# The second dense step in f32r parts, and the adjacency turned inside the lin stage

### What is the reference?

```python
h1 = _layer_norm(x + attn_out, g1, be1)
ff = jax.nn.relu(h1 @ W1 + b1) @ W2 + b2            # 512 -> 1024 -> 512: "ff1" and "ff2"
x  = x + _layer_norm(h1 + ff, g2, be2)              # "x1"
h  = jnp.maximum(_layernorm(x, axis=-1), 0.0)       # "h2", turned to "hT2"
x2 = _prelu(h @ lin_W.T + lin_b, lin_a)             # "lin"
agg = jax.ops.segment_sum(x2[src], dst, num_segments=n)
h  = x2 + agg                                       # "agg0": one product with (adjacency + 1)
...                                                 # c1_0, c2_0, batch norm, a second such round, two more layers
# in the last layer: w[r] = sum over 30 bases of att[r, b] * basis[b], twice: the "units" below
```

### Which lines change?

- ff2 runs on f32r parts: 96 products of three kinds (hi*hi, hi*lo, lo*hi) in place of 32 in f32. ACT writes the rounded relu output of ff1 (ff1_hi) ahead of the f32 one, DVE the remainder (ff1_lo), and both engines split the weights f2a and f2b.
- The semaphore "ff1", which frees ff1's banks and lets ff2 start, is now raised by DVE behind ff1_lo.
- f2b lands where c1_0 did, c1_0 in another slot; the load of lin waits for all 8 tiles of ff1 (before: 4), that of c1_1 for ff2 (before: for the split of c1_0).
- The four turns of the adjacency move from behind ff1 to before and behind the last lin tile; its rounded copy moves from DVE to ACT, behind the split of c1_0.
- The two turns of h2 inside ff2's last tile stand behind its k = 1 and k = 5, in place of ahead of k = 0.

```diff
@@ -82,22 +82,23 @@
            "c1_0", "c2_0", "c1_1", "c2_1", "gcn", "root1", "root2")
 
 
-PLACE = {"q": 0, "k": 1, "v": 2, "o": 3, "f1a": "hT", "f1b": "landing", "f2a": "hT", "f2b": 0, "lin": 1,
-         "c1_0": "landing", "c2_0": "hT", "c1_1": "landing", "c2_1": "hT", "gcn": "landing", "root1": 2,
+PLACE = {"q": 0, "k": 1, "v": 2, "o": 3, "f1a": "hT", "f1b": "landing", "f2a": "hT", "f2b": "landing", "lin": 3,
+         "c1_0": 1, "c2_0": "hT", "c1_1": "landing", "c2_1": "hT", "gcn": "landing", "root1": 2,
          "root2": 3}
 
 
-PARTS = {"f1a": (0, "k_psum", C), "f1b": (1, "o_psum", C), "lin": (1, "ff1_psum", 2 * C),
+PARTS = {"f1a": (0, "k_psum", C), "f1b": (1, "o_psum", C), "f2a": ("f2a", "weight_parts", 2 * C),
+         "f2b": ("f2b", "ff1_psum", C), "lin": (1, "ff1_psum", 2 * C),
          "c1_0": (0, "ff2_psum", C), "c2_0": (1, "lin_psum", C), "c1_1": (0, "c1_0_psum", C),
          "c2_1": (1, "c2_0_psum", C), "gcn": (0, "c1_1_psum", C), "root1": (None, "agg2_psum", C), "root2": (None, "root_psum", C)}
 IN_PARTS = tuple(PARTS)
 LAST_READ = {"f1a": ("v_psum", C), "f1b": ("v_psum", C), "f2a": ("weight_parts", C),
-             "c1_0": ("weight_parts", 2 * C), "f2b": ("ff1_psum", C), "lin": ("ff1_psum", C),
-             "c2_0": ("ff2_psum", C), "c1_1": ("weight_parts", 4 * C),
-             "c2_1": ("weight_parts", 5 * C), "gcn": ("weight_parts", 6 * C),
+             "f2b": ("weight_parts", 2 * C), "c1_0": ("ff1_psum", C), "lin": ("ff1_psum", 2 * C),
+             "c2_0": ("ff2_psum", C), "c1_1": ("ff2_psum", C),
+             "c2_1": ("weight_parts", 7 * C), "gcn": ("weight_parts", 8 * C),
              "root1": ("c2_1_psum", C), "root2": ("c2_1_psum", C)}
 
-T_ORDER = ("h1T", "hT2", "agg0", "agg1", "agg2")
+T_ORDER = ("h1T", "ff1", "ff1_second", "hT2", "agg0", "agg1", "agg2")
 
 
 ROWS = ("bv", "bo", "g1", "be1", "b2", "g2", "be2", "lin_b", "lin_a", "gcn_b", "bias1", "bias2")
@@ -137,7 +138,7 @@
 
         xr = sb("xr", [P, C, D])
         hr = sb("hr", [P, C, D])
-        hT = sb("hT", [P, C, D])
+        hT, hT_r = places([("hT", [P, C, D], F32)], [("hT_r", [P, C, D], F32R)])
 
 
         qkw, hT_hi, hT_lo = places(
@@ -184,6 +185,7 @@
             [("root_hi", [P, C, D], F32R), ("root_lo", [P, C, D], F32R)])
 
         x_hi, x_lo = root_hi, root_lo
+        ff1_hi, ff1_lo = (root_hi, root_lo), (y0_hi, y0_lo)
         Y_parts = ((y0_hi, y0_lo), (y1_hi, y1_lo))
         src_f, dst_lo, rel1, field, minus_w = (edge_f[:, a, :] for a in range(5))
         weight_f = edge_w[:, :].bitcast(F32)
@@ -230,6 +232,10 @@
         def weight_parts(name):
             if PARTS[name][0] is None:
                 return root_hi, root_lo
+            if name == "f2a":
+                return xT_lo, hT_r
+            if name == "f2b":
+                return w0_hi, y1_lo
             return ((w0_hi, w0_lo), (w1_hi, w1_lo))[PARTS[name][0]]
 
         def need_row(eng, name):
@@ -358,9 +364,9 @@
                 load_row("be2", "h_plus_bo")
                 load_row("lin_b", "h1")
                 load_row("lin_a", "h1")
-                load_weight("c1_0")
+                load_weight("f2b")
                 load_row("gcn_b", "h1_plus_b2")
-                for n in ("f2b", "lin"):
+                for n in ("c1_0", "lin"):
                     load_weight(n)
                 load_row("bias1", "x1")
                 load_row("bias2", "x_plus")
@@ -395,8 +401,6 @@
 
                     need_weight(act, name)
                     act.wait_ge(sem(PARTS[name][1]), PARTS[name][2])
-                    if name == "c1_0":
-                        act.wait_ge(sem("weight_parts"), 3 * C)
                     for k in range(C):
                         act.copy(weight_parts(name)[0][:, k, :], weight(name)[:, k, :]).then_inc(
                             sem("weight_hi"), 1)
@@ -525,10 +529,13 @@
                     turn("h1T", hT_hi, c, 0)
                 stage_units(2)
                 split_weight("f1b")
+                split_weight("f2a")
                 for t in range(2 * C):
+                    act.wait_ge(sem("ff1_psum"), t + 1)
+                    act.activation(ff1_hi[t // C][:, t % C, :], bank[t % C][:, :], ACT.Relu, bias=col("b1", t))
                     take("ff1", s01[:, t, :], t, col("b1", t), ACT.Relu)
-                for c in range(C):
-                    turn("adjT", adjT, c)
+                    if t == C:
+                        split_weight("f2b")
                 stage_units(2)
                 split_weight("lin")
                 for c in range(C):
@@ -541,6 +548,12 @@
                     relu_norm(3, c, "h2")
                 turn("hT2", hT_hi, 3)
                 split_weight("c1_0")
+                for c in range(C):
+                    turn("adjT", adjT, c)
+                act.wait_ge(sem("adjT"), C)
+                act.wait_ge(sem("deg"), 1)
+                for c in range(C):
+                    act.copy(adjT_r[:, c, :], adjT[:, c, :]).then_inc(sem("adjT_r"), 1)
                 stage_units(4)
 
                 def batch_norm(l, c):
@@ -934,25 +947,32 @@
                     T_lo("h1T", c, 0)
                 split_weight("f1b")
 
+                split_weight("f2a")
                 for c in range(C):
                     after(step(dve.tensor_tensor(adj[:, c, :], cnt[:, 0, c, :], cnt[:, 1, c, :], ALU.add)))
                     dve.tensor_tensor(adj[:, c, blk(P, c)], adj[:, c, blk(P, c)], ident[:, :],
                                       ALU.add).then_inc(sem("adj"), 1)
+
+                def ff1_parts(t):
+                    dve.wait_ge(sem("T_hi"), T_ORDER.index("ff1") * C + t + 1)
+                    dve.tensor_tensor(ff1_lo[t // C][:, t % C, :], s01[:, t, :],
+                                      ff1_hi[t // C][:, t % C, :].bitcast(F32), ALU.subtract).then_inc(sem("ff1"), 1)
+
+                need_row(dve, "be2")
+                for c in range(C):
+                    ff1_parts(c)
+                    dve.wait_ge(sem("h1T_psum"), c + 1)
+                    dve.tensor_tensor(vr[:, c, :], vr[:, c, :], row("b2"), ALU.add).then_inc(sem("h1_plus_b2"), 1)
+                    dve.wait_ge(sem("h0"), c + 1)
+                    dve.tensor_tensor(xr[:, c, :], xr[:, c, :], row("be2"), ALU.add).then_inc(sem("x_plus"), 1)
+                for c in range(C):
+                    ff1_parts(C + c)
+                    split_weight("f2b", (c,))
                 for c in range(C):
                     dve.wait_ge(sem("adj"), c + 1)
                     n = step(dve.reduce_sum(gcn_s[:, c, 0:1], adj[:, c, :], axis=mybir.AxisListType.X))
                 after(n)
                 dve.reciprocal(gcn_s[:, :, 1], gcn_s[:, :, 0]).then_inc(sem("deg"), 1)
-                for c in range(C):
-                    dve.wait_ge(sem("h1T_psum"), c + 1)
-                    dve.tensor_tensor(vr[:, c, :], vr[:, c, :], row("b2"), ALU.add).then_inc(sem("h1_plus_b2"), 1)
-                need_row(dve, "be2")
-                for c in range(C):
-                    dve.wait_ge(sem("h0"), c + 1)
-                    dve.tensor_tensor(xr[:, c, :], xr[:, c, :], row("be2"), ALU.add).then_inc(sem("x_plus"), 1)
-                dve.wait_ge(sem("adjT"), C)
-                for c in range(C):
-                    dve.tensor_copy(adjT_r[:, c, :], adjT[:, c, :]).then_inc(sem("adjT_r"), 1)
 
                 def split(x, c, done):
 
@@ -1392,21 +1412,17 @@
                 pe.wait_ge(sem("h1T"), C)
                 parts_stage("f1a", hT_parts, None, "ff1_psum", order=BY_TILE)
                 parts_stage("f1b", hT_parts, "ff1", "ff1_psum", order=BY_TILE)
-                for c in range(C):
-                    turn(adj, c, "adj", "adjT")
                 units(2)
-                need_weight(pe, "f2a")
-                need_weight(pe, "f2b")
-                w_a, w_b = weight("f2a"), weight("f2b")
-                for c in range(C):
-                    if c == C - 1:
-                        turn(hr, 0, "h2", "hT2", "adjT")
-                        turn(hr, 1, "h2", "hT2", "adjT")
+                for c in range(C):
                     for k in range(2 * C):
-
+                        if c == C - 1 and k in (C // 2, 2 * C - 2):
+                            turn(hr, k // C, "h2", "hT2")
+                        need_parts("f2a" if k < C else "f2b")
                         pe.wait_ge(sem("ff1"), max(k + 1, C + c + 1))
-                        mm = pe.matmul(bank[c][:, :], s01[:, k, blk(P, c)], (w_a if k < C else w_b)[:, k % C, :],
-                                       start=(k == 0), stop=(k == 2 * C - 1))
+                        for i, j in ((0, 0), (0, 1), (1, 0)):
+                            mm = pe.matmul(bank[c][:, :], (ff1_hi, ff1_lo)[i][k // C][:, k % C, blk(P, c)],
+                                           weight_parts("f2a" if k < C else "f2b")[j][:, k % C, :],
+                                           start=(k == 0 and i == j), stop=(k == 2 * C - 1 and i == 1))
                     mm.then_inc(sem("ff2_psum"), 1)
```

(23 more changed lines are left out.)

### What did one profiled run look like?

The page is one execution under the profiler, slowest core; times in us unless marked ns, Lnnn a source line. Parts: engine busy times, 40 slices in busy tenths (PEclk is TensorE's granted clock), DMA queues, the critical chain, the costliest instruction groups (busy, mean ns, idle before and its releaser), DMA issues.

```text
span 494.0 us, 6104 instructions
## 1 busy us (share of the span) xinstructions
PE 450.1 (91%) x2182; PEld 271.0 (55%) x2182; DVE 345.2 (70%) x753; ACT 230.4 (47%) x405; POOL 19.1 (4%) x43
## 2 busy tenths in 40 slices
PE   1699999989778799999999899799989899999997
PEld 1343433443223243784447577578647478888885
DVE  4687887799999778914687785558687858585312
ACT  4697884676696642323113234444563352511210
POOL 3110000001000000010000000000000000000000
PEclk9999999999999899999999999899999899999999
DMA  8982444205999974975029949460597404000002
GB/s 284 344 348 90 167 130 157 99 1 196 389 419 417 389 287 167 391 302 193 0 74 392 386 170 361 171 250 27 229 409 252 172 21 172 1 0 1 1 1 85
DMA packets 18456, 98.14 MB, mean 199 GB/s; under 512 B 3711, under 2 KB 4095, under 8 KB 7935
## 3 DMA queue, kind: packets, MB, share of 16 engines
q1 hardware_dynamic: 14871, 73.58, 39.3%
q0 software_dynamic: 3552, 24.12, 12.8%
HBM read 92.45 MB, written 5.24 MB: 198 GB/s over the span
## 4 chain that ended last, share of the span: by engine, by line
PE 67%; DMA 15%; DVE 10%; ACT 4%; issue 2%; SPq 1%; DVEq 0%
DMA bring<-in_basis 13%; PE bank L1191 12%; PE sbank L1508 9%; PE bank L1260 7%; PE sbank L1243 6%; PE bank L1521 6%; PE sbank L1177 6%; PE bank L1408 6%; PE bank L1493 4%; PE bank L1227 3%; DMA alph<-in_alphas 3%; PE bank L1177 2%; PE sbank L1367 2%; DVE stat L717 2%; PE sbank L1161 2%
## 5 line engine op out<-in xcount | busy, mean ns | idle before, releaser
L712 DVE TENSOR_SCALAR cnt<-iota_row,edge_f 128x512 bf16<-128x512 f16 x132 | 41.0, 346 | 4.5 <-PE sbank L1243 4.5
L1177 PE MATMUL sbank<-bring,attw 120*32 120x512 f32 x320 | 40.6, 617 | 2.7 <-DMA bring<-in_basis 2.7
L377 ACT ACTIVATE stat<-stat 128x1 f32<-128x1 f32 x32 | 6.5, 202 | 57.6 <-DVE stat L720 57.5
L407 ACT ACTIVATE s<-bank,colsb 128x512 f32<-128x512 f32 x24 | 16.5, 687 | 35.8 <-PE bank L1191 35.8
L1243 PE MATMUL sbank<-cnt,adjT 128*128 128x512 bf16 x132 | 30.3, 381 | 1.7 <-DVE cnt L712 1.7
L1177 PE MATMUL bank<-bring,attw 120*32 120x512 f32 x192 | 24.2, 618 | 8.3 <-DMA bring<-in_basis 8.2
L1260 PE MATMUL bank<-hT,wring 128*128 128x512 f32 x64 | 30.6, 623 | 0.0
L464 ACT ACTIVATE adjT<-distance,edge_w,edge_f 128x128 bf16<-128x128 bf16 x61 | 29.2, 479 | 1.4 <-PE sbank L1243 1.4
L1110 DVE SCALAR_TENSOR_TENSOR y_lo<-sbank,gate,y_hi 128x512 fp32r<-128x512 f32 x16 | 11.8, 749 | 22.6 <-ACT y_hi L639 22.5
L439 ACT ACTIVATE distance<-iota_row,edge_f 128x128 bf16<-128x128 f16 x61 | 24.4, 401 | 4.5 <-DVE edge_f L756 2.8
L709 DVE TENSOR_SCALAR adjT<-iota_row,edge_f,edge_w 128x128 bf16<-128x128 f16 x71 | 21.8, 307 | 6.4 <-PE sbank L1243 6.4
(11 more groups left out here) (209 smaller groups left out, 1014.6 us busy)
## 6 DMA issues: line engine op xcount, KB each, us to landing
bring<-in_basis SPq DMA_DIRECT2D x63, 1024.0 KB, 8.3
wring<-in_weights POOLq DMA_DIRECT2D x8, 1024.0 KB, 9.3
w_scratch<-stage SPq DMA_DIRECT2D x64, 64.0 KB, 6.3
hT<-in_weights POOLq DMA_DIRECT2D x4, 1024.0 KB, 5.1
landing<-in_weights POOLq DMA_DIRECT2D x4, 1024.0 KB, 8.6
qkw<-w_scratch POOLq DMA_DIRECT2D x2, 2048.0 KB, 8.7
rring<-in_rows POOLq DMA_DIRECT2D x12, 256.0 KB, 7.6
xr<-in_x SPq DMA_DIRECT2D x4, 256.0 KB, 4.3
```

The lines of the kernel that those rows point to most:

```text
L712: dve.tensor_scalar(hot_s[:, n % HOT, :], iota[:, :], src_f[:, n:n + 1], None, ALU.is_equal).then_inc(sem("hot_ready"), 1)
L1177: mm = pe.matmul(unit_bank(b)[32 * j:32 * j + 32, :], attw[0:KB, u // UNITS, g, :], bring[0:KB, u % BATCH, j, :], start=(g == 0), stop=(g ...
```

### How long did it take before?

| | before |
|---|---|
| median of 3 runs | 495.31 us (494.41 to 497.62) |
| profiled execution, its own time | 495.8 us |
| its span | 494.0 us |
| granted TensorE clock, mean | 0.989 |
| PE busy | 450.1 us (91%) |
| DVE busy | 345.2 us (70%) |
| ACT busy | 230.4 us (47%) |
| share of the chain of waits: PE, DMA, DVE, ACT | 67%, 15%, 10%, 4% |

### What did the forecast say?

PE was taken to bound ff1 and ff2, the basis loads what follows. Gains of 5.6 (ff2) and 2.4 us (hand-off, turns) make 8.0; less 0.5 to 1 for c1_1, about 7.3 remain: 488.0 us, range 485.3 to 491.5.

### Did it help?

The edit saved 1.5% of the run time.

| | before | after |
|---|---|---|
| median | 496.47 us (4 runs, 494.41 to 498.37) | 488.95 us (4 runs, 487.91 to 491.63) |
| ratio, 95% interval | | 0.985 [0.981, 0.989] |
| profiled execution, span | 495.8, 494.0 us | 488.97, 487.2 us |
| granted TensorE clock, mean | 0.989 | 0.992 |

A forecast was written before the change was run, and what follows sets the result against it.

The forecast's parts named there:

- ff2 in parts costs 22.9 us, as the 96 products of ff1 do: In ff2: 96 products at 22.0 us plus 0.9 us of turns make 22.9 us against 28.5, a gain of 5.6.
- The hand-off and the adjacency's turns, 2.4 us, leave the path between ff1 and ff2: Between ff1's end (221.7 us) and the units at 224.2: hand-off and adjacency turns leave, a gain of 2.4 us.
- What is added fits: Around ff1: ACT's two 0.69 us passes fit each 2.75 us tile; DVE's 16 added operations are 11 us, less rounding.
- Behind ff2 the chain runs through the basis loads, and the turns moved into the lin stage stand in their 15 us shadow: Behind ff2: basis loads start earlier by whatever ff2 ends earlier; turns moved into lin are hidden behind those loads, 15 us.
- The load of c1_1 beside the basis loads costs 0.5 to 1 us: On the DMA queues shared with the basis: c1_1's 1 MB takes 2.7 us, of which 0.5 to 1 is charged.
- DVE needs about 5 us for a tile of ff2, starts 3 us late, and the lag hides behind the basis loads: In ff2's norms: DVE needs about 5 us per 5.5 us tile; its lag of some 3 us hides behind basis loads.
- Nothing later takes the gain back: After the changed stretch: nothing is tied to absolute time, so about 7.3 us reach the end.
- The side "slower": Ahead of ff2's norms: DVE's 9.5 us net, fully on the path, eat the 8.0, giving 497 us; over 1% slower: 0.05.

### Why was the prediction right, and where it was not?

The prediction was 488.0 us, by a gain of 8.0 us at the end of the second dense step (ff2) of which 7.3 should reach the end. The time was 488.95 us, a ratio of 0.985 [0.981, 0.989] to before. The main cause is the one named: **ff2 in three f32r products takes 22.95 us in place of 28.54, and PE's time there passes one for one to the steps behind it.** With a fourth product ff2 took 7.25 us longer, and the aggregation still started 22.3 us behind its end. What of such a step reaches the end is shown less sharply: with the fourth product the median rose by 11.2 us, of which the profiled execution had 3.3 us outside the changed stretch, unexplained.

Step by step:

- *ff2 in parts costs 22.9 us, as the 96 products of ff1 do.* Right: 22.95 us. One f32 product of 128x512 takes 27.67 us / 32 = 0.865 us, three f32r ones 22.1 / 96 x 3 = 0.69 us. The Trainium skill (FP8 and Floating Point Precision, section "TensorE Precision Notes") says that true FP32 takes four passes through the array, all pairs of high and low halves. By that rule the trace agrees: 0.865 us is 3.8 times one f32r product of 0.23 us, and three in place of four is where the gain lies.
- *The hand-off and the adjacency's turns, 2.4 us, leave the path between ff1 and ff2.* Right: from ff1's end to ff2's start 4.30 us became 1.86 us, and 1.85 us with this move alone.
- *What is added fits.* This step failed ahead of ff2. DVE splits two weights and builds the adjacency (3.7 us) before it reaches the remainders of ff1's tiles, and they now free ff1's banks. DVE was through with the fourth one at 214.02 us, 1.75 us after ACT (212.27 us), and PE resumed at 214.08 us, 1.24 us behind its last product, where they otherwise stand 0.23 us apart: ff1 took 23.48 us instead of 22.08. With the additions moved into DVE's later gaps ff1 took 22.40 us. The prediction had added up DVE's work but charged it to the norms behind ff2 alone, not to the semaphore that changed hands.
- *Behind ff2 the chain runs through the basis loads, and the turns moved into the lin stage stand in their 15 us shadow.* This step failed too. The gain did pass on, but through PE's own work: from ff2's end to the aggregation the changed kernel waits for no basis load. Without the turns the aggregation started 20.43 us behind ff2's end in place of 22.40, so their 1.9 us (1.97 by this difference) are paid in full. The shadow was a misreading of the chain: it showed one DMA piece of 15.29 us, but PE worked through nearly all of it, on lin and three units. What PE really waited for stands in the list of waits of the kernel before (engine, line, releaser: us, times, longest):

```profile
PE sbank L1227 <- ACT stage L421: 1.1, 1, 1.1
PE sbank L1177 <- DMA bring<-in_basis: 0.6, 1, 0.6
```

  PE waited 0.6 us for a basis load and 1.1 us for ACT. The 0.6 us of the second row were all the room there was. 1.9 us of turns less 0.6 us is the 1.3 us by which this part grew (21.11 to 22.40 us). With the turns moved and ff2 left in f32 it grew by 0.95.
- *The load of c1_1 beside the basis loads costs 0.5 to 1 us.* Not seen: the changed kernel has no wait for the basis between 224 and 276 us, and none appeared when the turns were taken out.
- *DVE needs about 5 us for a tile of ff2, starts 3 us late, and the lag hides behind the basis loads.* Right that it costs nothing, but two of the sizes were off and the reason was another. The 6.2 us of waiting that it read hold 3.4 us ahead of the first tile; behind the later two DVE waited 1.39 us of 6.87, so it needs 5.4 to 5.5 us a tile, as long as PE's tiles of 5.5 us now take. It started the first norm at 231.66 us, about 1 us behind the end of ff2's first tile, and kept up. PE waited for nothing from DVE between 224 and 276 us: its one wait there is 1.3 us for ACT.
- *Nothing later takes the gain back.* Right: from the units behind the second aggregation to the end it is 168.71 and 168.78 us.

So the changed stretch gave -5.59 - 2.44 + 1.40 + 1.29 = -5.3 us, not the 7.3 predicted: the 8.0 us came as forecast, but costs of 2.7 us stood against them in place of 0.7. That the time still came out within 1 us of the forecast is in part luck. The profiled execution of before also lost 1.6 us to a lower clock in the second aggregation (granted 0.59 from 316 to 320 us), which the changed kernel's did not. That is no effect of ff2 in parts that these runs could establish: the changed kernel with the additions spread had the spell too, and so had the kernel with the turns moved alone. Counted from 495.31 us, the median of before that the prediction started from (496.47 us with a fourth run), the gain is 6.4 us, 1.1 us more than the stretch gave. At equal mean clock the repeated runs give the change -6.5 +- 1.2 us, which reaches to both 5.3 and 7.3.

The side "slower" (DVE's added work in full on the path, 497 us) stayed away: of 8.5 us that DVE gained in work, 1.4 us reached the path.

### What carries over to other kernels?

A long DMA piece in the chain of waits says which event came last, not that the compute engine was idle under it: before hiding work there, read that engine's own idle time in the list of waits, here 0.6 us under a piece of 15.3. When the signal that frees a buffer passes from one engine to another, put the new owner's whole queue ahead of it in the sum, not only the added operation. Where f32 products bound PE, three f32r products in their place save a fifth of their time (27.7 to 22.1 us). How much of that is left is settled by where the splits and what stands ahead of them lie in the other queues: here 1.4 us were lost that way, and 1.1 us of them came back when the additions of the adjacency moved behind the remainders.

### What did the runs show of the hardware?

- The same kernel's time moved with the granted clock: over 61 executions 0.35 +- 0.07 us for each 0.001 of its mean. The kernel before alone spread from 492.73 us at 0.999 to 499.81 us at 0.985. A difference below 1% is better read from stages of the trace than from the medians.
- The clock fell at the second aggregation in the traces of three kernels and stayed up in those of the other three, and the same work from the first aggregation to the units took 49.6 us in the first three and 47.9 us in the others. In the kernel before it fell to 0.59, when PE had been busy 1.5 of the 4 us ahead; its f32r products of 128x512 stood 0.43 us apart in the fall (316.2 to 317.5 us) and 0.23 us apart once it was over. The Trainium skill (TensorE: Matmul & The Clock Gate, section "What's actually happening") says that the throttled state is the default and that activity releases it; the trace agrees, with the engine idle for more than half of the 4 us before the fall and back at 1.00 from 320 us, when it had been fully busy. What decides between a fall and none is not shown: with the fourth product PE was busy 1.62 of the 4 us ahead of the same aggregation, and the clock stayed at 1.00.
- Four f32r products took longer than the one f32 product in whose place they stand: 29.3 us against 27.7 for the same step (both without the turns inside it), 0.229 us each against 0.865 / 4 = 0.216.
